# Self attention apply: value products of four heads side by side every second step, and other unread products in the first batch

### What does this kernel compute?

```python
def attention(x, ctx, Wq, Wk, Wv, Wo, bo, heads):      # x 8 x 256 x 320, heads 20, head width 16
    q = fq_sym(x @ Wq); k = fq_sym(ctx @ Wk); v = fq_sym(ctx @ Wv)
    ...
    w = jax.nn.softmax(scores, axis=-1)
    w = fq_zero(w)                                      # rounded to 255 levels of the overall maximum
    out = jnp.einsum('bhnm,bhmd->bhnd', w, v)
    out = out.transpose(0, 2, 1, 3).reshape(b, n, c)
    return out @ Wo + bo
h = attention(layer_norm(x, ...), layer_norm(x, ...), ...); x = x + h    # self: stages l0s
h = attention(layer_norm(x, ...), ctx, ...); x = x + h                   # cross: stages l0c
```

### Which lines change?

The value products of two pairs are issued together at every odd step, one step later for the first pair of the two. The place of a head in the slots changes so that four consecutive heads take the four slots of a tile, and the next four the other halves. The rounded weights get a fourth buffer; the output tile moves into memory that the l0s weights held, and its clearing goes. Unread products are added ahead of the first queries (8), after them (3), ahead of the first transpose (5), and in steps of the first batch (3, and 4 where there were 2). The l0c stage takes the same loop, with the 4 where there were 2 and none of the other added ones.

```diff
 def head_rows_at(h):
-    return 2 * (h // 4) + h % 2, h // 2 % 2
+    return PER_TILE * (h // (2 * PER_TILE)) + h % PER_TILE, h // PER_TILE % 2
...
-WARM_REDUCED, WARM_MISSING, WARM_LATENT = 7, 3, 2
+WARM_REDUCED, WARM_MISSING, WARM_LATENT = 7, 3, 4
+WARM_SHIFTS, WARM_TURN, WARM_TURNED_NORM, WARM_LIGHT = 8, 3, 5, 3
...
-        BUFFERS = 3
+        BUFFERS, INT_BUFFERS, GROUPS = 3, 4, PAIRS // 2
...
-        oT = P.sb("oT", [128, 3, N])
+        oT = G.qw["l0s_wqkv"][:, 0, 0:3 * N].rearrange("p (c n) -> p c n", n=N)
...
+                    if (i, kind, c) == (0, "xT", 0):
+                        for _ in range(WARM_TURNED_NORM):
+                            nc.tensor.matmul(banks[m][:, 0:128], G.ident[:, :], G.ident[:, :], start=True, stop=True)
...
-                def weights_times_v(n):
-                    i, p = divmod(n, PAIRS)
+                def weights_times_v(m):
+                    i, g = divmod(m, GROUPS)
...
-                    pe.wait_ge(rounded.sem, n + 1)
+                    pe.wait_ge(rounded.sem, 2 * m + 2)
                     for k, kk in enumerate(key_tiles):
-                        for a in range(2):
-                            row, second = slots[a][0] % PER_TILE * SLOT, slots[a][1]
-                            h = 2 * p + a
-                            last = nc.tensor.matmul(o_tile(tile)[row:row + SLOT, :],
+                        for c in range(PER_TILE):
+                            h = g * PER_TILE + c
+                            slot, second = head_rows_at(h)
+                            row = slot % PER_TILE * SLOT
+                            last = nc.tensor.matmul(o_tile(slot // PER_TILE)[row:row + SLOT, :],
                                                     V[0:kk, i % 2, k, h * SLOT:(h + 1) * SLOT],
-                                                    E_int[0:kk, n % BUFFERS, a, k * N:(k + 1) * N],
+                                                    E_int[0:kk, (2 * m + c // 2) % INT_BUFFERS, c % 2,
+                                                          k * N:(k + 1) * N],
...
+                    P.warm_bank(pe, 0, WARM_SHIFTS)
                 else:
                     P.warm_bank(pe, 0, WARM_SHARED)
                 pe.wait_ge(*shifts_ready.at(0, 1))
                 bank_use(0, "q", 0)
+                if own_kv:
+                    P.warm_bank(pe, 0, WARM_TURN)
                 for n in range(batches * PAIRS):
                     i, p = divmod(n, PAIRS)
                     scores(i, p)
-                    if n >= 2:
-                        weights_times_v(n - 2)
+                    if n >= 3 and n % 2:
+                        weights_times_v(n // 2 - 1)
...
                     if p not in USES and i == 0:
                         warm(WARM_LATENT)
-                for n in (batches * PAIRS - 2, batches * PAIRS - 1):
-                    weights_times_v(n)
+                    elif own_kv and i < 1 and (p not in USES or USES[p][0][0] == "q"):
+                        warm(WARM_LIGHT)
+                weights_times_v(batches * GROUPS - 1)
...
-                    for s in range(2):
-                        out = V[0:kp, i % 2, :, :].rearrange("p t (m s a r) -> p (t m) s a r", s=2, a=2, r=SLOT)
+                    for t in range(KT):
+                        for s in range(2):
+                            out = V[0:kp, i % 2, t, :].rearrange("p (g a r) -> p g a r", a=PER_TILE, r=SLOT)
...
-                        if n >= BUFFERS:
-                            v.wait_ge(pv_done.sem, n - BUFFERS + 1)
+                        if n >= INT_BUFFERS:
+                            v.wait_ge(pv_done.sem, (n - INT_BUFFERS) // 2 + 1)
```

More of the change, by code:

```diff
@@ L1825, in apply_phase @@
         E = P.sb("E", [128, BUFFERS, 2, KT * N])
-        E_int = P.sb("E_int", [128, BUFFERS, 2, KT * N], BF16)
-        oT = P.sb("oT", [128, 3, N])
+        E_int = P.sb("E_int", [128, INT_BUFFERS, 2, KT * N], BF16)
+        oT = G.qw["l0s_wqkv"][:, 0, 0:3 * N].rearrange("p (c n) -> p c n", n=N)
         logs = P.sb("logs", [128, batches * HALVES * HEADS])
@@ L1830, in apply_phase @@
         last_pair_of = [3, 7, 9]
-        o_rows = [128, 128, 64]
         CHUNKS = [(0, 1), (2, 3), (4,)]
@@ L1862, in apply_phase @@
         v_ready = P.event("v_ready", 1)
-        scores_ready, exp_ready, rounded, pv_done = (P.event(n, PAIRS) for n in
-                                                     ("scores_ready", "exp_ready", "rounded", "pv_done"))
+        scores_ready, exp_ready, rounded = (P.event(n, PAIRS) for n in ("scores_ready", "exp_ready", "rounded"))
+        pv_done = P.event("pv_done", GROUPS)
         o_copied = P.event("o_copied", O_TILES)
@@ L1979, in scores @@
                     last.then_inc(scores_ready.sem, 1)
-                def weights_times_v(n):
-                    i, p = divmod(n, PAIRS)
-                    if p == 0:
+                def weights_times_v(m):
+                    i, g = divmod(m, GROUPS)
+                    if g == 0:
                         pe.wait_ge(*v_ready.at(i, 1))
-                    if own_kv and n == 0:
+                    if own_kv and m == 0:
                         pe.wait_ge(context_read, START_LATE)
-                    slots = [head_rows_at(2 * p + a) for a in range(2)]
-                    tile = slots[0][0] // PER_TILE
-                    if i >= 1 and p == 0:
+                    if i >= 1 and g == 0:
@@ L1991, in weights_times_v @@
                         pe.wait_ge(*o_copied.at(i - 1, 3))
-                    if i >= 1 and p == 4:
+                    if i >= 1 and g == 2:
                         pe.wait_ge(*o_copied.at(i - 1, 2))
-                    if p == 8:
+                    if g == 4:
                         pe.wait_ge(*o_copied.at(i, 1))
-                    pe.wait_ge(rounded.sem, n + 1)
+                    pe.wait_ge(rounded.sem, 2 * m + 2)
                     for k, kk in enumerate(key_tiles):
-                        for a in range(2):
-                            row, second = slots[a][0] % PER_TILE * SLOT, slots[a][1]
-                            h = 2 * p + a
-                            last = nc.tensor.matmul(o_tile(tile)[row:row + SLOT, :],
+                        for c in range(PER_TILE):
[3 more added lines that the diff above has]
+                            last = nc.tensor.matmul(o_tile(slot // PER_TILE)[row:row + SLOT, :],
@@ L2002, in weights_times_v @@
                                                     V[0:kk, i % 2, k, h * SLOT:(h + 1) * SLOT],
-                                                    E_int[0:kk, n % BUFFERS, a, k * N:(k + 1) * N],
+                                                    E_int[0:kk, (2 * m + c // 2) % INT_BUFFERS, c % 2,
+                                                          k * N:(k + 1) * N],
                                                     start=k == 0 and not second,
-                                                    stop=k == KT - 1 and bool(second),
+                                                    stop=k == KT - 1 and (second == 1 or g == GROUPS - 1),
@@ L2104, in values @@
                     kp = key_tiles[0]
-                    for s in range(2):
-                        out = V[0:kp, i % 2, :, :].rearrange("p t (m s a r) -> p (t m) s a r", s=2, a=2, r=SLOT)
-                        src = v_scaled[0:kp, :].rearrange("p (m s a d) -> p m s a d", s=2, a=2, d=DH)
-                        last = nc.vector.tensor_scalar(out[:, :, s, :, s * DH:(s + 1) * DH], src[:, :, s], MAGIC, None,
-                                                       ALU.subtract)
+                    for t in range(KT):
+                        for s in range(2):
+                            out = V[0:kp, i % 2, t, :].rearrange("p (g a r) -> p g a r", a=PER_TILE, r=SLOT)
+                            src = v_scaled[0:kp, t * C:(t + 1) * C].rearrange("p (g a d) -> p g a d", a=PER_TILE, d=DH)
+                            last = nc.vector.tensor_scalar(out[:, s::2, :, s * DH:(s + 1) * DH], src[:, s::2],
+                                                           MAGIC, None, ALU.subtract)
                     last.then_inc(v_ready.sem, 1)
                 def outputs_out(i, c):
-                    v.wait_ge(*pv_done.at(i, last_pair_of[c] + 1))
-                    nc.vector.tensor_copy(oT[0:o_rows[c], c, :], o_tile(c)[0:o_rows[c], :]).then_inc(o_copied.sem, 1)
+                    v.wait_ge(*pv_done.at(i, last_pair_of[c] // 2 + 1))
+                    nc.vector.tensor_copy(oT[:, c, :], o_tile(c)).then_inc(o_copied.sem, 1)
                 def rows_added(i, t):
@@ L2166, in _ @@
                         v.wait_ge(exp_ready.sem, n + 1)
-                        if n >= BUFFERS:
-                            v.wait_ge(pv_done.sem, n - BUFFERS + 1)
+                        if n >= INT_BUFFERS:
+                            v.wait_ge(pv_done.sem, (n - INT_BUFFERS) // 2 + 1)
                         kk = key_tiles[0]
```

(2 more changed lines are left out.)

### What does the profiler show before the change?

How to read it: one execution, slowest core, us unless ns; L and a number is a source line. 1 busy time by engine, 2 the same in 40 slices (tenths; PEclk the granted TensorE clock), 3 DMA queues, 4 the chain that set the end, 5 groups by cost and what they waited for, 6 DMA issues and landing times. The chain is left out here.

```text
span 897.1 us, 15513 instructions; the slowest of 8 cores (885.7 to 897.1 us)
## 1 busy us (share of the span) xinstructions
PE 797.7 (89%) x5674; PEld 465.5 (52%) x5674; DVE 484.6 (54%) x942; ACT 430.1 (48%) x892; POOL 198.9 (22%) x394
## 2 busy tenths in 40 slices
PE   7998989999989999898799988999888898689875
PEld 5555643333344444444555566666565666456653
DVE  5566588888444688876677623124353215333421
ACT  1221258888855567763178861203436111660640
POOL 1003355665250001000487410020010001001000
PEclk9999999999985799999999989999999997779996
DMA  8300000000000000000001523030070405000000
GB/s 232 90 1 1 0 2 2 3 1 2 2 0 1 2 1 1 1 1 0 8 16 22 168 98 127 14 93 1 1 257 1 155 0 166 1 1 1 0 1 15
DMA packets 15369, 33.42 MB, mean 37 GB/s; under 512 B 7744, under 2 KB 11360, under 8 KB 14656
## 3 DMA queue, kind: packets, MB, share of 16 engines
q1 hardware_dynamic: 14720, 30.95, 11.0%
q10 hardware_dynamic: 576, 1.48, 0.6%
HBM read 31.02 MB, written 0.33 MB: 35 GB/s over the span
## 5 line engine op out<-in xcount | busy, mean ns | idle before, releaser
L1769 DVE TENSOR_REDUCE max_all<-units 128x4 f32<-128x1024 f32 (+1 forms) x120 | 144.1, 1202 | 35.2 <-PE units L1591 19.6
L1739 ACT ACTIVATE l0s_statistics_E<-units,scalars 128x512 f32<-128x512 f32 x160 | 105.5, 691 | 20.3 <-PE units L1614 19.3
L2083 ACT ACTIVATE l0s_apply_E<-units,scalars 128x1024 f32<-128x1024 f32 x80 | 88.0, 1117 | 31.7 <-PE units L1973 31.3
L2171 DVE TENSOR_SCALAR l0s_apply_E_int<-l0s_apply_E 128x1024 bf16<-128x1024 f32 x80 | 57.3, 716 | 38.6 <-ACT l0s_apply_E L2083 34.7
L1614 PE MATMUL units<-l0s_statistics_shifted,arena 32*128 32x256 bf16 x320 | 59.5, 271 | 9.0 <-ACT l0s_statistics_E L1739 8.9
L1200 PE MATMUL units<-l0s_wqkv_sb,project_turned 128*128 128x320 f32 x192 | 58.3, 447 | 1.4 <-DVE project_turned L1032 1.4
L1739 ACT ACTIVATE l0c_statistics_E<-units,scalars 120x512 f32<-120x512 f32 x80 | 51.9, 689 | 15.1 <-PE units L1611 14.9
L1627 PE MATMUL units<-l0s_statistics_E,l0s_statistics_ones 128*32 128x256 f32 x640 | 50.9, 391 | 0.7 <-ACT l0s_statistics_E L1739 0.4
L1200 PEld LDWEIGHTS units<-l0s_wqkv_sb,project_turned 128*128 128x128 f32 x192 | 35.2, 193 | 20.4 <-issue 7.6
L538 ACT ACTIVATE arena<-units,l_bias 128x104 f32<-128x104 f32 (+2 forms) x112 | 36.8, 384 | 14.4 <-DVE l_bias L595 14.4
L2001 PE MATMUL units<-l0s_apply_E_int,l0s_apply_V 128*32 128x256 bf16 x320 | 35.0, 303 | 6.8 <-DVE l0s_apply_oT L2115 3.5
(11 more groups left out here) (408 smaller groups left out, 1582.0 us busy)
## 6 DMA issues: line engine op xcount, KB each, us to landing
arena<-in_l0f_w SPq DMA_DIRECT2D x1, 3840.0 KB, 15.7
weights<-in_l1f_w SPq DMA_DIRECT2D x1, 3840.0 KB, 15.1
x_sb<-in_x SPq DMA_DIRECT2D x1, 1600.0 KB, 7.7
arena<-in_l0f_w SPq DMA_DIRECT2D x1, 1600.0 KB, 18.9
weights<-in_l1f_w SPq DMA_DIRECT2D x1, 1600.0 KB, 18.3
arena<-in_l_wo SPq DMA_DIRECT2D x1, 1600.0 KB, 8.6
l0s_wqkv_sb<-in_l0s_wqkv ACTq DMA_DIRECT2D x3, 480.0 KB, 7.2
ctx_blocks<-l0c_statistics_k_rows SPq DMA_DIRECT2D x28, 37.5 KB, 2.0
```

Source lines behind the costliest of these rows:

```text
L1739: nc.scalar.activation(E[0:key_parts, m % E_UNITS, 0:cols], exp_bank(m)[0:key_parts, 0:cols], ACT.Exp, scale=S[0:key_parts, SCORE:SCORE + ...
L1769: nc.vector.tensor_reduce(G.max_all[:, i * HALVES:(i + 1) * HALVES, AT_ONCE * p:AT_ONCE * (p + 1)] .rearrange("p t h -> p h t"), scores_of ...
L2083: nc.scalar.activation(E[0:kk, n % BUFFERS], unit(n)[0:kk, :, 0:KT * N], ACT.Exp, scale=S[0:kk, SCORE:SCORE + 1]).then_inc(exp_ready.sem, 1)
L2171: nc.vector.tensor_scalar(E_int[0:kk, n % BUFFERS].rearrange("p a n -> p (a n)"), E[0:kk, n % BUFFERS].rearrange("p a n -> p (a n)"), MAGI ...
```

### What were the times without the change?

| what | value |
|---|---|
| median of 3 runs | 894.43 us (894.12 to 897.13) |
| profiled execution, its own time | 898.91 us |
| its span on the slowest core (core 3) | 897.1 us |
| spans of the eight cores | 885.7 to 897.1 us |
| mean granted TensorE clock of the cores | 0.937 to 0.952 |
| TensorE matmul busy | 797.7 us (89%) |
| VectorE busy | 484.6 us (54%) |
| ScalarE busy | 430.1 us (48%) |
| l0s apply, first to last exponential | 262.0 to 411.7 us |
| l0c apply, first to last exponential | 532.6 to 543.6 us |

### What was predicted before the run?

The prediction took TensorE to set the pace in the self attention's apply, and its clock in the first batch. It summed 894.4 - 10 - 3 - 6 + 2.5 to about 878 us, with 868 to 891 us to hold 8 times in 10.

### Faster or slower?

The kernel needs nearly the same time, 0.5% more.

| what | before | after |
|---|---|---|
| median of 20 runs each, us | 895.6 | 900.2 |
| ratio, 95% interval | 1 | 1.005 (1.0033 to 1.0066) |
| profiled execution's own time, us | 898.91 | 895.88 |
| spans of the eight cores, us | 885.7 to 897.1 | 889.4 to 894.1 |
| mean granted clock of the cores | 0.937 to 0.952 | 0.935 to 0.939 |

A forecast was written before the change was run, and what follows sets the result against it.

The forecast's parts named there:

- The first batch gets its clock back and 10 us: Self attention's apply, first batch: unread products cover the 1.99 us wait, full instead of half clock, 10 us won.
- The second batch gives 3 us: Self attention's apply: five unread products ahead of the first transpose cover the 1.24 us wait at 302 us, 3 us won.
- The products really run side by side, 0.33 to 0.45 us a group, 0.8 us a batch: Self attention's apply: eight value products take 0.33 to 0.45 us instead of 0.66; 0.8 us a batch, 6 us in all.
- The later batches stay at full clock: Self attention's apply, batches after the first: assumed in the sum without a term or size of its own.
- The cross attention's apply loses 2.5 us: Same loop in the cross attention: four unread products instead of two in six steps, each 0.55 us longer, 2.5 us lost.
- The strongest way to the other side: Self attention's apply: clock falls in first or later batches; 7 and 2.5 us lost, 6 won; near 898 us; slower: 0.08.

### Why was the prediction wrong?

The main cause of the measured outcome: the shorter value products left TensorE idle for longer at the turn of each batch of the self attention's apply (its first steps, up to the first output products of the batch before): 2.03 us of waits at full clock instead of 1.33 us. From the second turn on the granted clock fell to half at every one, on all eight cores, mostly for some 10 us, and a batch took 20.5 us instead of 17.35 us. That took 15.8 us, more than the 12.2 us that the first two batches gave. With two unread products ahead of the value products at each turn and nothing else changed, the kernel took 878.5 us, some 21 us less.

The prediction was 878 us (868 to 891), with a chance of 0.08 for slower; measured were 900.2 us, slower by 0.5%. Step by step:

- *The first batch gets its clock back and 10 us.* Right: 10.1 us up to the first output products, the clock at 1.00 instead of 0.50; 8.8 us of them come from the unread products (34.3 to 25.5 us with these alone). With the unread products alone the kernel took 885.95 us, 9.5 us less than the kernel before.
- *The second batch gives 3 us.* Nearly: 2.1 us up to its output products.
- *The products really run side by side, 0.33 to 0.45 us a group, 0.8 us a batch.* The size was right where the clock holds: eight products take 0.33 us, and a batch at full clock 16.4 us (with two unread products at the turn) instead of 17.35 us, 0.9 us less. The Trainium skill, TensorE: Matmul & The Clock Gate, section Measured speedup vs the span model, has three column tiles at 2.38 times the pace without tiling; these traces agree in kind, with eight products over four groups of 32 columns in 0.33 us and over two groups in 0.54 us.
- *The later batches stay at full clock.* This step failed. It stood in the sum unspoken: the freed time in steps where ScalarE sets the pace was counted as worth nothing, and idle time that is worth nothing to the order of the work was taken to cost nothing. At the turn the waits were 1.33 us before, and the clock held at 36 of 40 turns behind the second; they became 2.03 us, and it held at none of 48. With the side by side products alone the kernel took 904.4 us: that part by itself costs 9.0 us, though every product of it is faster.
- *The cross attention's apply loses 2.5 us.* It lost, but less: from its first scores to its output products it took 11.5 us before on the five cores where the clock held there, and 12.3 us after on all eight, 0.8 us more. On the slowest core before it had taken 13.8 us, as the clock fell at its start.
- *The strongest way to the other side.* It named the mechanism, the even steps leaving TensorE less busy and the clock falling in later batches. Its price, 6 us won against 9.5 us lost, was built from a first batch that might stay slow and from the added products, and no term in it was for a batch that becomes longer; so its 898 us lies near the measured time by luck, and its chance was too small. Rows to price it were at hand: the turn's waits of 1.33 us before, each value group taking 0.33 us out of that stretch, and a batch with a fall at its turn, 18.9 instead of 17.35 us on cores 2 and 6 of the kernel before. They would still have priced it too low, as the stretches at half clock became 10 us long and a batch 20.5 us.

That it is idle time, and not the load of four heads side by side: the clock held at more than half of the turns with four side by side once waits were filled with unread products (884.3 and 878.5 us). Nor is it the issue of two pairs together at every second step: with that kept and only two slots in use, which makes the products longer, the clock held at 43 of 48 turns (885.6 us). The Trainium skill, TensorE: Matmul & The Clock Gate, section A second HAM failure mode: psum-queue depth-cycling, tells of short idle times between groups of matmuls that make the clock go down and up again; this trace agrees, with no single wait over 0.8 us at a turn and a fall at each of them from the second on.

What stays open: what decides about a fall beside the idle time. The sum of the waits alone does not order the kernels. With 1.59 us (only two slots in use) the clock fell at five of 48 turns, with 1.33 us (only the unread products of the first batch added) at eight, with 0.65 + 0.66 us (one wait filled) at 20, with 2.03 us at all. Nor does any run show why a stretch at half clock is some 10 us long in the kernel after and some 3.5 us with one wait filled. Filling two steps, where one fill had to wait 1.06 us for its bank, gave 884.3 us, filling one 878.5 us; of these 5.8 us only 2.2 us lie in the self attention's apply (144.0 and 141.8 us, median of the cores), the rest behind it.

### What carries over to other kernels?

When TensorE sets the pace and a change shortens its products, look at the steps where another engine sets it: the freed time becomes idle time there. If the granted clock already falls at some of these steps, as at four of 40 turns of the kernel before, add unread products into that wait before counting any gain. Put them where their bank is already free and where what follows is held by another engine; a fill that itself waits, as the one with 1.06 us, gives part of it back (a batch at full clock took 16.6 us with it, 16.4 us without). Time such parts alone: here a part that wins 9.5 us and one that loses 9.0 us stood in one change.

### What did the runs show of the hardware that was not expected?

- Products of different 32-column groups run side by side even when the groups come one pair after another in the queue: eight products issued pair after pair took 0.34 us, issued four abreast 0.33 us. With two slots only the same eight took 0.54 us, and four took 0.33 us, so in two slots one run of eight is cheaper than two runs of four.
- Small changes in how long TensorE waits go with large ones in the clock. With 1.33 us of waits at a turn and the first batch mended the clock fell at one of six turns on each core, and a batch with a fall took 1.6 us longer (18.9 instead of 17.35 us). With 2.03 us it fell at every turn from the second on, and a batch took 20.5 us, 4.1 us more than the 16.4 us of a batch at full clock with the same products.
